# Copying the transposed probabilities of the short tiles on VectorE, those of the long tiles on ScalarE

**Profiler page.** The page is one execution under the profiler, slowest core; times in us unless marked ns, Lnnn a source line. Parts: engine busy times, 40 slices in busy tenths (PEclk is TensorE's granted clock), DMA queues, the critical chain, the costliest instruction groups (busy, mean ns, idle before and its releaser), DMA issues.

```text
span 1332.4 us, 36688 instructions
## 1 busy us (share of the span) xinstructions
PE 1274.7 (96%) x14536; PEld 885.8 (66%) x14536; DVE 976.3 (73%) x2077; ACT 899.1 (67%) x1961; POOL 662.6 (50%) x814
## 2 busy tenths in 40 slices
PE   4899999999999999999999999999999999869898
PEld 2566666666666666666666666666666666658787
DVE  5877777777777777777777777777777778768886
ACT  2677777777777777777777777777777777624343
POOL 1665555555555555555555555555555555313222
PEclk8999999999999999999999999999999999969999
DMA  6222121121112222222222121121112222000000
GB/s 186 49 49 49 42 49 45 46 49 43 33 40 49 50 49 49 49 49 49 49 49 49 42 49 45 45 49 43 33 40 50 49 49 65 2 1 9 16 16 25
DMA packets 34341, 59.89 MB, mean 45 GB/s; under 512 B 7104, under 2 KB 17408, under 8 KB 34176
## 3 DMA queue, kind: packets, MB, share of 16 engines
q1 hardware_dynamic: 29952, 55.50, 17.3%
q10 hardware_dynamic: 4224, 2.10, 0.5%
HBM read 5.15 MB, written 2.10 MB: 5 GB/s over the span
## 4 chain that ended last, share of the span: by engine, by line
PE 88%; DVE 6%; issue 2%; ACT 2%; POOL 1%; DMA 1%; SPq 0%; DVEq 0%; ACTq 0%; POOLq 0%
PE s_ps L894 29%; PE o_ps L929 18%; PE turned L905 15%; PE m_ps L862 10%; PE m_ps L853 9%; PE turned L1074 2%; DVE neg_max L641 1%; PE turned L1064 1%; DVE xT L681 1%; DVE stats L600 1%; PE turned L1076 1%; POOL probs L389 1%; ACT probs L441 1%; PE s_ps L1034 1%; PE s_ps L1035 1%
## 5 line engine op out<-in xcount | busy, mean ns | idle before, releaser
L641 DVE TENSOR_REDUCE neg_max<-s_ps 128x1 f32<-128x1024 f32 x512 | 621.4, 1214 | 296.6 <-PE s_ps L894 296.5
L360 POOL TENSOR_SCALAR probs<-probs,rden 128x1024 f32<-128x1024 f32 (+7 forms) x512 | 376.4, 748 | 513.1 <-DVE rden L658 513.1
L450 ACT COPY probsT<-turned 128x1024 f32<-128x1024 f32 (+7 forms) x512 | 330.1, 645 | 263.8 <-PE turned L905 260.6
L441 ACT ACTIVATE probs<-s_ps,neg_max 128x1024 f32<-128x1024 f32 (+7 forms) x512 | 382.6, 747 | 48.7 <-DVE s_ps L647 41.9
L905 PEld LDWEIGHTS turned<-ident,probs 64*128 64x128 f32 x4608 | 192.6, 138 | 154.8 <-issue 108.3
L929 PE MATMUL o_ps<-probsT,v 128*64 128x128 f32 (+1 forms) x3456 | 295.0, 309 | 0.0
L929 PEld LDWEIGHTS o_ps<-probsT,v 128*64 128x64 f32 x3456 | 212.8, 137 | 95.1 <-issue 63.6
L905 PE MATMUL turned<-ident,probs 64*128 64x64 f32 x4608 | 249.6, 231 | 7.7 <-ACT probsT L450 2.8
L894 PE MATMUL s_ps<-k_high,q_high 64*128 64x512 f32 x512 | 246.6, 482 | 10.7 <-DMA k_low_swap<-k_low 7.9
L894 PE MATMUL s_ps<-k_high_swap,q_high_swap 64*128 64x512 f32 x512 | 246.9, 482 | 3.1 <-ACT probs L441 3.1
L894 PE MATMUL s_ps<-k_low,q_high 64*128 64x512 f32 x512 | 202.5, 395 | 0.0
(11 more groups left out here) (130 smaller groups left out, 1524.4 us busy)
## 6 DMA issues: line engine op xcount, KB each, us to landing
q_high_swap<-q_high SPq DMA_DIRECT2D x64, 256.0 KB, 3.4
q_low_swap<-q_low SPq DMA_DIRECT2D x64, 256.0 KB, 4.3
k_high_swap<-k_high SPq DMA_DIRECT2D x64, 128.0 KB, 2.2
k_low_swap<-k_low SPq DMA_DIRECT2D x64, 128.0 KB, 2.3
stream<-in_L_attn_x SPq DMA_DIRECT2D x4, 512.0 KB, 5.8
out<-wqk ACTq DMA_DIRECT2D x8, 256.0 KB, 2.3
wo<-in_L_attn_Wo SPq DMA_DIRECT2D x1, 512.0 KB, 6.7
wqk<-in_L_attn_Wq SPq DMA_DIRECT2D x1, 448.0 KB, 6.5
```

The costliest lines, as they stand in the source:

```text
L360: nc.gpsimd.tensor_scalar(pr[:, 0:(t + 1) * P], pr[:, 0:(t + 1) * P], rden[:, s % STEPS:s % STEPS + 1], 1.0, ALU.mult, ALU.mult).then_inc( ...
L441: nc.scalar.activation(probs[s % P_SLOTS][:, 0:(t + 1) * P], s_ps[k][:, 0:(t + 1) * P], ACT.Exp, bias=neg_max[:, s % STEPS:s % STEPS + 1], ...
L450: nc.scalar.copy(probsT[group % 3][:, row:row + t + 1, block % 2, :].rearrange("p j (r q) -> p r j q", r=2), turned[:, :, 0:(t + 1) * DH]. ...
L641: nc.vector.tensor_reduce(neg_max[:, s % STEPS:s % STEPS + 1], s_ps[k][:], AX.X, ALU.max, negate=True)\
```

**Timings so far.**

| what | value |
|---|---|
| time, median of 3 runs | 1334.57 us (1333.95 to 1334.83) |
| the profiled execution's own time | 1334.56 us |
| its span in the trace | 1332.4 us |
| TensorE matmuls busy (PE) | 1274.7 us, 96% |
| TensorE weight loads busy (PEld) | 885.8 us, 66% |
| VectorE busy (DVE) | 976.3 us, 73% |
| ScalarE busy (ACT) | 899.1 us, 67% |
| GpSimd busy (POOL) | 662.6 us, 50% |
| copies of the transposes (L450, ScalarE, 512 of them) | 330.1 us busy, mean 645 ns |
| chain that ended last | PE 88%, DVE 6%, issue 2%, ACT 2% |

**Task.**

```python
def _L0_attn_ref(x, Wq, Wkv, Wo, bo):
    q = (x @ Wq).reshape(B, N, H, Dh).transpose(0, 2, 1, 3)
    kv = x @ Wkv
    k = kv[..., :H * Dh].reshape(B, N, H, Dh).transpose(0, 2, 1, 3)
    v = kv[..., H * Dh:].reshape(B, N, H, Dh).transpose(0, 2, 1, 3)
    s = jnp.einsum('bhid,bhjd->bhij', q * scale, k)
    gm = jax.lax.stop_gradient(jnp.max(s, axis=-1, keepdims=True))
    causal_mask = jnp.triu(jnp.ones((N, N), bool), 1)
    p = jnp.where(causal_mask, 0.0, jnp.exp(s - gm))
    num = jnp.einsum('bhij,bhjd->bhid', p, v)
    out = num / (jnp.sum(p, axis=-1, keepdims=True) + EPS)
    out = out.transpose(0, 2, 1, 3).reshape(B, N, H * Dh)
    return out @ Wo + bo
x = x + _L0_attn_ref(_layernorm(x, axis=-1), ...)
x = x + _L0_ffn_ref(_layernorm(x, axis=-1), ...)
```

**Patch.** VectorE copies the short tile out of `turned`, at the end of its block; ScalarE keeps the long tiles' copies. The one semaphore for the copies becomes two. On ScalarE a block's order changes from "short exp of the block before, its unit, long copy, long exp, short copy" to "long copy, long exp, unit, short exp", all of the same block (the copies still belong to two blocks before).

```diff
@@ -202,7 +202,8 @@
         rden_ready = sem("rden_ready")
         scaled = sem("scaled")
         t_ready = sem("t_ready")
-        t_taken = sem("t_taken")
+        long_taken = sem("long_taken")
+        short_taken = sem("short_taken")
         pv_done = sem("pv_done")
         o_taken = sem("o_taken")
         projected = sem("projected")
@@ -442,14 +443,14 @@
                                      ACT.Exp, bias=neg_max[:, s % STEPS:s % STEPS + 1],
                                      accum_out=exp_sum[:, s % STEPS:s % STEPS + 1]).then_inc(exp_done, 1)
 
-            def take_T(block, k):
-                group, t = block // 2, tile_of(block, k)
-                row = GROUPS[group % 4][0] + 1 if k == 0 else 0
+            def take_long(block):
+                group, (short, long) = block // 2, GROUPS[block // 2 % 4]
                 at_least(sc, pv_done, group - 2)
-                sc.wait_ge(t_ready, 2 * block + k + 1)
+                sc.wait_ge(t_ready, 2 * block + 1)
                 nc.scalar.copy(
-                    probsT[group % 3][:, row:row + t + 1, block % 2, :].rearrange("p j (r q) -> p r j q", r=2),
-                    turned[:, :, 0:(t + 1) * DH].rearrange("p r (j q) -> p r j q", q=DH)).then_inc(t_taken, 1)
+                    probsT[group % 3][:, short + 1:short + long + 2, block % 2, :]
+                    .rearrange("p j (r q) -> p r j q", r=2),
+                    turned[:, :, 0:(long + 1) * DH].rearrange("p r (j q) -> p r j q", q=DH)).then_inc(long_taken, 1)
 
             def take_wide(m, what, c):
                 i = PARTS.index((what, c))
@@ -476,25 +477,20 @@
             for n in range(PAIRS):
                 for e in range(BLOCKS):
                     block = n * BLOCKS + e
-                    if block > 0:
-                        exps(block - 1, 1)
-                        take_unit(*divmod(block - 1, BLOCKS))
                     if n > 0 and e % 4 == 0:
                         take_heads(n - 1, e // 4)
                     if block >= 2:
-                        take_T(block - 2, 0)
+                        take_long(block - 2)
                     exps(block, 0)
-                    if block >= 2:
-                        take_T(block - 2, 1)
+                    take_unit(n, e)
+                    exps(block, 1)
                     if n == PAIRS - 1 and e == 4:
                         sc.wait_ge(w_wide_loaded, 2 * 16)
                         nc.scalar.copy(w_high[:], w_wide).then_inc(w_high_ready, 1)
             end = PAIRS * BLOCKS
-            exps(end - 1, 1)
             take_heads(PAIRS - 1, 0)
             for block in (end - 2, end - 1):
-                for k in range(2):
-                    take_T(block, k)
+                take_long(block)
             take_heads(PAIRS - 1, 1)
             sc.wait_ge(var_ready, 3)
             nc.scalar.activation(std[:, 0:TILES - TB], var[:, 0:TILES - TB],
@@ -646,6 +642,15 @@
                 diagonal = s_ps[k][:, tile_cols(tile_of(block, k))]
                 nc.vector.tensor_tensor(diagonal, diagonal, later[:], ALU.add).then_inc(max_ready, 1)
 
+            def take_short(block):
+                group, short = block // 2, GROUPS[block // 2 % 4][0]
+                at_least(dve, pv_done, group - 2)
+                dve.wait_ge(t_ready, 2 * block + 2)
+                nc.vector.tensor_scalar(
+                    probsT[group % 3][:, 0:short + 1, block % 2, :].rearrange("p j (r q) -> p r j q", r=2),
+                    turned[:, :, 0:(short + 1) * DH].rearrange("p r (j q) -> p r j q", q=DH), 1.0, None,
+                    ALU.mult).then_inc(short_taken, 1)
+
             def denominators(block):
                 e = block % BLOCKS
                 dve.wait_ge(exp_done, 2 * block + 2)
@@ -698,6 +703,8 @@
                         invert(block - 1)
                     row_max(block, 1)
                     mask(block, 1)
+                    if block >= 2:
+                        take_short(block - 2)
                     if UNITS[e][0] == "project" and n > 0:
                         add(n - 1, UNITS[e][1])
                     if n == PAIRS - 1 and e == 6:
@@ -706,6 +713,8 @@
                                                 ALU.subtract).then_inc(w_low_ready, 1)
             denominators(PAIRS * BLOCKS - 1)
             invert(PAIRS * BLOCKS - 1)
+            for block in (PAIRS * BLOCKS - 2, PAIRS * BLOCKS - 1):
+                take_short(block)
             spread(0, TILES - TB)
             dve.wait_ge(std_ready, 3)
             link(nc.vector.reciprocal(rstd[:, 0:TILES - TB], std[:, 0:TILES - TB]))
@@ -897,7 +906,10 @@
             def transposes(block, k):
                 slot = (2 * block + k) % P_SLOTS
                 pe.wait_ge(scaled, 2 * block + k + 1)
-                at_least(pe, t_taken, 2 * block + k)
+                if k == 0:
+                    at_least(pe, short_taken, block)
+                else:
+                    pe.wait_ge(long_taken, block + 1)
                 for j in range(tile_of(block, k) + 1):
                     for r in range(2):
 
@@ -912,7 +924,8 @@
                 every, some = products(g), (slice(middle(g), None) if second else slice(0, middle(g)))
                 buf = probsT[group % 3]
                 if not second:
-                    pe.wait_ge(t_taken, 4 * group + 4)
+                    pe.wait_ge(long_taken, 2 * group + 2)
+                    pe.wait_ge(short_taken, 2 * group + 2)
                     pe.wait_ge(v_taken, n * 2 + 2)
                     if g % 2 == 0:
                         at_least(pe, o_taken, n * 2 + g // 2)
```

**After the run.** Run time went up by 0.55%.

| | before | after |
|---|---|---|
| time, median | 1334.26 us (1332.93 to 1334.83, 4 runs) | 1341.28 us (1340.58 to 1342.25, 4 runs) |
| span of the profiled execution | 1332.4 us | 1338.4 us |
| VectorE busy | 976.3 us, 73% | 1096.4 us, 82% |
| ScalarE busy | 899.1 us, 67% | 818.2 us, 61% |

The ratio is 1.0055 with a 95% interval of 1.0041 to 1.0069: the change makes the kernel 0.55% slower, 0.28 us beyond the upper end of the forecast range. In two of the runs further down one execution stood far off the others (3995 and 2937 us); their medians are given without it.

The account below looks back on a forecast made before the run. The prediction took TensorE to bound the kernel in the attention stage, busy 497.09 of 500 us. It set 5 us saved against 4 to 6 us lost, so no change that counts: 1335.0 us, range 1329 to 1341.

Parts of the forecast that it names:

- Its own terms, 3 to 6 and 1 to 2 us: Attention: 3 to 6 us lost in four-tile blocks' hand-off over 32 pairs, 1 to 2 us by late row maxima.
- The removed wait: Attention: TensorE no longer waits for ScalarE's short exp, 0.18 us about once a pair; at most 5.8 us saved.
- The loss limited to the four-tile blocks: Long transposes wait for VectorE's short copy: 0.04 to 0.09 us in two four-tile blocks a pair, 3 to 6 us.
- TensorE's room: Attention: TensorE, busy 497.09 of 500 us, bounds the kernel; the change wins only what little it still waits for.
- The size of the copy: 512-column short copy: estimated 0.68 us on VectorE against 0.59 us on ScalarE, 0.09 us more.
- VectorE starting 0.05 us after TensorE instead of 0.10: Start of the short copy: VectorE starts 0.05 us after TensorE is done, where ScalarE took 0.10 us.
- VectorE's higher load: Attention: additions after copies delay row maxima up to 0.45 us, mostly slack; 1 to 2 us lost, VectorE still short of TensorE.
- The strongest way that I named to the other side: VectorE's copies cost no more than ScalarE's, so the removed wait comes through whole: about 1329 us; faster by over 0.2%: 0.30.

**Why the prediction was wrong.**

The forecast was no change, 1335.0 us, with a saving of 5 us set against a loss of 4 to 6 us. (Its own terms, 3 to 6 and 1 to 2 us, make 4 to 8 us, so they leaned 1 us to the slower side.) The kernel took 1341.28 us instead of 1334.26 us, a ratio of 1.0055 (1.0041 to 1.0069).

The main cause: one PSUM buffer carries the transposes of the short and of the long tile in turn, and TensorE can't start the long ones until the short ones have been copied out. This hand-off limits TensorE behind copies of three and of four tiles (384 and 512 columns). VectorE takes longer for that copy than ScalarE (692 against 587 ns for four tiles, 558 against 480 ns for three), and the difference goes into TensorE's time: the four blocks of a pair that come behind such copies lost 0.40 us together, 12.0 us over the 30 pairs measured (a pair is two heads, worked off in eight blocks). Three runs show it. With VectorE copying only one- and two-tile short tiles, the kernel took 1331.3 us, faster than before. With VectorE copying only three- and four-tile ones, it took 1347.3 us (there TensorE's wait for ScalarE's exp was back as well). And with every short copy cut in two, ScalarE and VectorE each taking one bank at the same time, it took 1310.39 us.

Point by point:

- **The removed wait, at most 5.8 us and booked at 5: right in kind, too small in size.** TensorE had waited for ScalarE's four-tile exp, which stood behind a copy in ScalarE's order. The block with this wait shortened by 0.233 us in each pair, where 0.18 us was booked. With small gains in two other blocks this is 0.30 us a pair, 9.1 us over the 30 pairs measured.
- **The loss limited to the four-tile blocks: this is the step that failed.** Seeing that the long transposes start after the scores have ended behind a four-tile copy, I took only those blocks to be at the limit, 3 to 6 us over 64 blocks. In fact the blocks behind three-tile copies were at it as well. They lost 0.109 and 0.105 us each, as much as the four-tile ones with 0.064 and 0.122 us. The two blocks that were booked at nothing cost 6.4 us over 30 pairs, nearly the whole 7.0 us by which the kernel got slower. The list of waits hardly shows them: before the change the long transposes behind a three-tile copy began 0.03 us ahead of the scores' modelled end, and after it 0.08 us behind (means of the traces), less than the shortest wait listed.
- **TensorE's room, read from its 497.09 busy of 500 us: wrong.** It was said that the change could win only what little TensorE still waits for. With the short copies cut in two, the smallest on VectorE alone and the last pair's on ScalarE alone, the kernel took 2.4% less, with TensorE busy 497.94 of 500 us. The busy time had waits in it, and the three-tile ones among them.
- **The size of the copy, estimated at 0.68 us against 0.59: nearly right.** It was 0.692 against 0.587 us.
- **VectorE starting 0.05 us after TensorE instead of 0.10: wrong.** That was read from a row maximum behind scores, whose end is modelled. Behind short transposes VectorE's copy started 0.11 to 0.13 us after the last transpose's end (means by size), ScalarE's 0.10 us. The credit of 0.05 us a copy was no credit.
- **VectorE's higher load, booked at 1 to 2 us for additions that follow a copy: wrong place.** In the body of the attention no cost of it was found: with the short transposes moved ahead of the value products, VectorE made the same copies and no wait of TensorE for an exp or a copy was listed. (That kernel took 1359.88 us, for a reason that was not tried by itself.) But in the last pair VectorE also takes statistics for the feed-forward layer, was busy 29.16 of 30.20 us, and the stretch grew by 2.2 us. With the last pair's copies back on ScalarE the kernel took 1337.21 us (ratio 1.0029, 1.0018 to 1.0041), and 1.9 of the 2.2 us came back in the trace.
- **The new order on ScalarE: without effect once VectorE copies.** With the old order and VectorE's copies the kernel took 1341.85 us. With the new order and ScalarE's copies it took 1344.76 us, since the short copy then queues behind the exp: a one-tile copy started 0.35 us after the transposes instead of 0.10 us (means of the traces). The second semaphore costs nothing either (1334.49 us with it alone).

The sum as the traces have it: 3.2 us net in pairs 2 to 31 (0.41 us lost and 0.30 us gained in each), 2.2 us in the last pair, 0.7 us ahead of the second pair, so 6.1 us by the start of the last block; the difference of the medians is 7.0 us. What the 0.7 us at the start are was not looked into; single traces differ there by nearly as much (with the two semaphores alone, which cost nothing, the second pair began 0.5 us earlier than before). Nor was it tried to take the statistics themselves out of the last pair.

The strongest way that I named to the other side, 1329 us if VectorE's copies cost no more, is near to what the kernel took when VectorE had the small copies only, 1331.3 us. They cost VectorE more even so (292 against 267 ns for one tile, 425 against 373 ns for two), but there TensorE did not get later by it.

**What to carry to other kernels.**

Where one buffer is handed back and forth between TensorE and a copying engine, price a move of the copy by how long the buffer is held, start lag and release included, and not by which engine has time to spare. Check each size of the copy against the slack, since a wait that hides behind modelled matmul ends, or is short, does not appear in the list of waits. If the buffer spans two PSUM banks, let two engines empty one bank each: here that took 1.8% off, and 2.4% with the smallest copies on VectorE alone and the last pair's on ScalarE alone (1301.28 us).

**What the runs showed of the hardware.**

TensorE's busy share did not tell how full it was. In the same 500 us window it was busy 497.09 us in the kernel before (1334 us), 497.94 us in the fastest one (1301.28 us), and 500.00 us in the slowest (1359.88 us). The Trainium skill, "Perfetto Trace Analysis", section "Identifying the Most-Contended Engine", says that matmul busy time is a bad measure and points to the weight loads' busy share. The traces agree in part: weight loads were busy 335.53, 345.26 and 330.72 us of the 500, most in the fastest kernel. But the changed kernel had 330.44 us at 1341.28 us, no more than the slowest.

The hand-off, from the end of the short transposes to the next long weight load, grows with the copy (means, worked out from the traces): 478, 588, 689 and 797 ns for one to four tiles with ScalarE; 527, 654, 800 and 921 ns with VectorE; 461, 524, 601 and 655 ns with the copy halved between them. About 0.21 us of it is not the copy: 0.10 us until ScalarE starts and 0.11 us from the copy's end to TensorE's next load. The second part was 0.07 us in the fastest kernel, where TensorE waited for VectorE's semaphore first and ScalarE's second, and 0.115 us with the two waits the other way round; the order alone was not tried.

Moving the short transposes ahead of the value products made TensorE change between its 64*128 and 128*64 shapes four times a block instead of twice. A block then took 4.49 us with no wait in it that its trace shows, against 4.26 us in the fastest kernel, which makes the same matmuls. That the changes of shape are the cause is not shown: they were not tried by themselves.
